# Adjacency in fp16, features in two fp16 parts and a nine-row remainder in all four graph gathers of a four-layer graph network

**Trace summary.** One profiled execution on the slowest core, in us unless ns is written; L12 is line 12 of the kernel. 1 busy time (PEld: TensorE's weight loads), 2 busy tenths in 40 slices (PEclk: granted clock), 3 DMA queues, 4 the chain that ended last, 5 costly groups with the idle time before them and its releaser, 6 DMA issues. The chain is left out here.

```text
span 3423.1 us, 45604 instructions
## 1 busy us (share of the span) xinstructions
PE 2969.2 (87%) x16831; PEld 1873.5 (55%) x16831; DVE 1606.2 (47%) x3322; ACT 1005.0 (29%) x2331; POOL 1169.7 (34%) x1440
## 2 busy tenths in 40 slices
PE   8898999899899989979996956999599968499874
PEld 4543577565567755545544635777256645245553
DVE  8743436733462763566415454222425366531453
ACT  3202235423332632222113323444202225300132
POOL 2020577566367747823202212111003216200032
PEclk9998989899888989989997987999799979799887
DMA  2002345333144524340100005999401049500088
GB/s 58 1 25 80 100 152 152 120 99 102 37 132 143 162 82 122 119 113 31 34 0 25 28 23 218 417 417 413 141 0 39 19 170 338 180 13 0 30 317 272
DMA packets 163439, 421.44 MB, mean 123 GB/s; under 512 B 23576, under 2 KB 75320, under 8 KB 139738
## 3 DMA queue, kind: packets, MB, share of 16 engines
q1 hardware_dynamic: 148715, 368.22, 31.9%
q0 software_dynamic: 12960, 42.48, 3.2%
q10 hardware_dynamic: 1555, 7.95, 0.9%
HBM read 328.43 MB, written 90.15 MB: 122 GB/s over the span
## 5 line engine op out<-in xcount | busy, mean ns | idle before, releaser
L2201 POOL TENSOR_SCALAR raw<-raw 128x512 f32<-128x512 f32 x380 | 253.4, 667 | 1319.0 <-PE ps L405 626.6
L417 PE MATMUL ps<-units,ARENA 128*125 128x512 f16 x2880 | 637.1, 383 | 9.8 <-DVE ARENA L1471 5.3
L405 PE MATMUL ps<-ARENA,units 128*128 128x500 f16 (+1 forms) x2952 | 536.7, 344 | 7.6 <-ACT ARENA L1112 5.4
L417 PEld LDWEIGHTS ps<-units,ARENA 128*125 128x125 f16 x2880 | 391.4, 138 | 250.3 <-DVE X L1933 16.5
L405 PEld LDWEIGHTS ps<-ARENA,units 128*128 128x128 f16 x2952 | 289.8, 98 | 254.3 <-issue 20.0
L1459 DVE TENSOR_TENSOR ARENA<-tmp,ARENA 128x500 f16<-128x500 f32 (+3 forms) x289 | 196.8, 685 | 407.2 <-ACT ARENA L1112 233.3
L373 PE MATMUL ps<-ident,ARENA 125*128 125x125 f32 x560 | 114.8, 360 | 208.6 <-ACT ARENA L1148 57.4
L1111 ACT ACTIVATE tmp<-ps,cols 128x500 f32<-128x500 f32 (+1 forms) x204 | 131.8, 646 | 460.5 <-PE ps L405 448.4
L431 PE MATMUL ps<-ARENA,AT 125*125 125x512 f32 x600 | 258.1, 592 | 1.6 <-DVE ARENA L1577 1.6
L2205 POOL TENSOR_TENSOR AT<-raw,AT 128x512 f16<-128x512 f32 x200 | 237.5, 1188 | 17.0
L2205 POOL TENSOR_TENSOR units<-raw,units 128x512 f16<-128x512 f32 x180 | 222.6, 1237 | 15.3
(11 more groups left out here) (398 smaller groups left out, 4266.3 us busy)
## 6 DMA issues: line engine op xcount, KB each, us to landing
ARENA<-split_d SPq DMA_DIRECT2D x135, 1024.0 KB, 12.0
raw<-in_moe SPq DMA_DIRECT2D x200, 256.0 KB, 3.1
split_d<-AT SPq DMA_DIRECT2D x200, 256.0 KB, 2.5
raw<-in_units SPq DMA_DIRECT2D x180, 256.0 KB, 2.5
ARENA<-split_d SPq DMA_DIRECT2D x27, 1280.0 KB, 8.9
adj_d<-AT SPq DMA_DIRECT2D x1, 5468.8 KB
AT<-adj_d SPq DMA_DIRECT2D x1, 5468.8 KB
rows_d<-ARENA SPq DMA_DIRECT2D x6, 896.0 KB
```

What stands on the lines that cost most here:

```text
L405: ins = pe.matmul(o[:, 0:nt * R], wt, mv_, start=(i == 0), stop=(i == len(steps) - 1))
L417: ins = pe.matmul(o[0:R, :], th(srcT, h, k, t, 1), w(k, g), start=(i == 0), stop=(i == len(steps) - 1))
L2201: pool.tensor_scalar(r, r, WEIGHT_SCALE, 1.0, ALU.mult, ALU.mult).then_inc(sem("pool_step"), 1)
```

**Starting point.**

| what | value |
|---|---|
| median of three runs | 3415.85 us (3414.68 to 3426.74) |
| the profiled execution | 3424.82 us, its span 3423.1 us |
| mean granted TensorE clock | 0.913 of full speed |
| TensorE matmuls (PE) busy | 2969.2 us, 87% of the span |
| TensorE weight loads (PEld) | 1873.5 us, beside the matmuls |
| VectorE / ScalarE / GpSimd busy | 1606.2 / 1005.0 / 1169.7 us |
| `gather_N` (L431), three gathers | 258.1 us of PE |

**Task.**

```python
edge_index = jnp.stack([src, dst])
xn = _layernorm(x, axis=-1)

# layer 0: loops added, both ends scaled by dis = rsqrt(deg)
h = x @ W.T + b
out = jax.ops.segment_sum(norm[:, None] * h[row], col, num_segments=n)

# layer 1: mean over the incoming edges
agg = jax.ops.segment_sum(x[src], dst, num_segments=n)
mean_agg = agg / jnp.maximum(cnt, 1.0)[:, None]
h = mean_agg @ W_l.T + b_l + x @ W_r.T

# layer 2: a sum over the incoming edges, and the node itself
agg = jax.ops.segment_sum(h[send], rec, num_segments=h.shape[0])
x = jax.nn.relu((h + agg) @ W1 + b1) @ W2 + b2

# layer 3: loops added, both ends scaled by dinv = rsqrt(deg)
H = X @ W
msgs = H[src] * norm[:, None]
out = jax.ops.segment_sum(msgs, dst, num_segments=N) + b
```

**Modification.** The adjacency is held as fp16 (ten tiles, half the space), and the features of a gather as a high and a low fp16 part, so one fp32 product becomes two fp16 products into the same bank. Counts over 2048 are not all exact in fp16: what rounding leaves of a row of source counts is held apart (`at_rest`), the source rows with a degree of 2048 or more are ranked and at most nine are selected by one-hot products (`select_at`, `select_x`), and one product of nine rows per output bank (`rest`) adds their remainder. The identity is added while the counts are built, so the node's own term is in the gather; layer 1 subtracts it again in its eviction. The high parts are written by ScalarE and the low ones by VectorE. In the first gather the fp16 tiles lie in Q and K, and ScalarE and VectorE prepare them beside the dense product in front of it. The transposes of layer 1 (features and result) and of layer 2 (features) stand between the target tiles or source tiles of the gather. Layer 2's banks are evicted by ScalarE (high part) and VectorE (low part), with no addition of the features. What is stored and loaded again is the fp16 adjacency with the selected rows.

```diff
--- before.py
+++ after.py
...
+SEL = 9
+MAX16 = 2048
...
-        def at(s, a, b):
...
+        def half_tile(buf, at_word):
...
+            return buf[0:R, at_word:at_word + N // 2].bitcast(F16)
+
+        def at(s, a, b, first=False):
+
+            if not first:
+                tile = half_tile(AT, s * (N // 2))
+            elif s < 8:
+                tile = half_tile(Q, s * (N // 2))
+            else:
+                tile = half_tile(K, (s - 8) * (N // 2))
+            return tile[:, a:b]
...
+        def at_rest(s):
+            return half_tile(AT, s * N)
...
+        def xs(part, t, first=False):
+
+            if not first:
+                tile = AT[0:R, XSEL_END + t * D:XSEL_END + (t + 1) * D]
+            elif t < 7:
+                tile = K[0:R, N + t * D:N + (t + 1) * D]
+            else:
+                tile = AT[0:R, N // 2 + (t - 7) * N:N // 2 + (t - 7) * N + D]
+            return tile.bitcast(F16)[:, part * D:(part + 1) * D]
...
-        adj_d = nc.dram_tensor("adj_d", (R, T * N), F32, kind="Internal").ap()
+        adj_d = nc.dram_tensor("adj_d", (R, SEL_END), F32, kind="Internal").ap()
...
-            def gather_N(src, src_name, name):
+            def select_x(first=False):
+
+                pe.wait_ge(*left("both"))
+                o = bank("both", "x_sel")
+                for k in range(T):
+                    ins = pe.matmul(o[0:SEL, :], sel16[first][:, k, 0:SEL], xs(0, k, first), start=(k == 0), stop=(k == T - 1))
...
+            def select_at(c):
+
+                t0, nt = CH[c]
+                pe.wait_ge(*left("act"))
+                o = bank("act", "at_sel")
+                for k in range(T):
+                    ins = pe.matmul(o[0:SEL, 0:nt * R], sel16[1][:, k, 0:SEL], at_rest(k)[:, t0 * R:(t0 + nt) * R], start=(k == 0), stop=(k == T - 1))
...
+            def gather_N(name, first=False, beside=None):
+
+                banks = []
+
+                def rest(dt):
+                    if dt == 0:
+                        pe.wait_ge(sem("x_sel"), s.more("x_sel", 1))
+                    if first and dt in CHUNK_STARTS:
+                        pe.wait_ge(sem("at_sel"), s.more("at_sel", 1))
+                    pe.matmul(banks[dt][0:R, :], at_sel[first][:, dt * R:(dt + 1) * R], x_sel[first], start=False, stop=True).then_inc(sem("filled_dve"), 1)
...
                 for dt in range(T):
                     pe.wait_ge(*left("dve"))
-                    o = bank("dve", name)
+                    banks.append(bank("dve", name))
                     for k in range(T):
-                        if src_name and dt == 0:
-                            pe.wait_ge(sem(src_name), s.more(src_name, 1))
-                        ins = pe.matmul(o[0:R, :], at(k, dt * R, (dt + 1) * R), nat(src, k), start=(k == 0), stop=(k == T - 1))
-                    ins.then_inc(sem("filled_dve"), 1)
+                        if dt == 0:
+                            pe.wait_ge(sem("xs"), s.more("xs", 1))
+                        for part in range(2):
+                            pe.matmul(banks[dt][0:R, :], at(k, dt * R, (dt + 1) * R, first), xs(part, k, first), start=(k == 0 and part == 0), stop=False)
+                    if dt == 0:
+                        if first:
+                            pe.wait_ge(sem("sel16"), s.more("sel16", 1))
+                        select_x(first)
+                    if first and dt == 1:
+                        pe.wait_ge(sem("at_rest"), s.more("at_rest", T))
+                        select_at(0)
+                        select_at(1)
+                    if dt >= 1:
+                        rest(dt - 1)
+                    if first and dt == 2:
+                        select_at(2)
+                    if beside:
+                        beside(dt)
+                rest(T - 1)
...
                     pe.matmul(psA[b][0:R, 0:a1 - a0], zero16[:, 0:R], iota16[:, a0:a1], start=True, stop=False)
+                    if a0 <= dt * R < a1:
+                        pe.matmul(psA[b][0:R, dt * R - a0:(dt + 1) * R - a0], ident16[0:R, 0:R], ident16[0:R, 0:R], start=False, stop=False, skip_group_check=True)
...
+            def flag_ranks(t):
+
+                if t != 7:
...
+                o = bank("dve", "read_dve")
+                pe.matmul(o[0:R, 0:T], lower16[0:R, 0:R], flag16, start=True, stop=False, skip_group_check=True)
+                for d in range(1, T):
+                    ins = pe.matmul(o[0:R, d:T], all16[0:R, 0:R], flag16[:, 0:T - d], start=False, stop=(d == T - 1), skip_group_check=True)
+                ins.then_inc(sem("filled_dve"), 1)
...
+            gemm_N("YT", lambda k, g: w[:, g, k, :], "hs", between=flag_ranks)
             free(u, "dve")
-            pe.wait_ge(sem("AT"), s.more("AT", 3 * T))
-            gather_N(Y, "hs", "gnn")
+            pe.wait_ge(sem("A16"), s.more("A16", T))
+            gather_N("gnn", first=True)
...
-            transposes_T(lambda t, a, b: nat(M, t, a, b), "xn", "lo_D")
-            pe.wait_ge(sem("adj_back"), 16 * len(PARTITION_CUTS))
-            gather_N(M, None, "agg")
...
+            def transposed_group(src, src_name, c, k):
...
+                    pe.wait_ge(sem(src_name), s.more(src_name, nt))
+                pe.wait_ge(*left("act"))
+                o = bank("act", "lo_D")
...
+                for j in range(nt):
+                    ins = pe.transpose(o[:, j * R:(j + 1) * R], nat(src, t0 + j, k * 128, (k + 1) * 128), ident[0:R, 0:R])
+                ins.then_inc(sem("filled_act"), 1)
...
+            def both_transposes(dt):
+
+                for g in (2 * dt, 2 * dt + 1):
+                    if dt < 6:
+                        transposed_group(M, "normed", g // KC, g % KC)
+                    elif dt < 8:
+                        transposed_group(Y, "agg", 0, g - 12)
+                if dt == T - 1:
+                    for k in range(KC):
+                        transposed_group(Y, "agg", 1, k)
+
+            pe.wait_ge(sem("adj_back"), 16 * ADJ_LOADS)
+            gather_N("agg", beside=both_transposes)
+            for k in range(KC):
+                transposed_group(Y, "agg", 2, k)
             pe.wait_ge(sem("lo_D"), s.more("lo_D", 12))
-            transposes_T(lambda t, a, b: nat(Y, t, a, b), "agg", "lo_D")
...
+            def columns_rest(k):
...
+                for c, (t0, nt) in enumerate(CH):
+                    pe.matmul(columns[k][c][:, 0:nt * R], x_sel[0][:, k * 128:(k + 1) * 128], at_sel[0][:, t0 * R:(t0 + nt) * R], start=False, stop=True)\
+                        .then_inc(sem(f"filled_{COLUMN_RINGS[k]}"), 1)
...
+            for k in range(KC):
+                ring = COLUMN_RINGS[k]
+                columns.append([])
+                for c in range(len(CH)):
+                    pe.wait_ge(*left(ring))
+                    columns[k].append(bank(ring, "agg"))
...
+                for q in range(T):
+                    if k == 0:
+                        pe.wait_ge(sem("xs"), s.more("xs", 1))
+                    if k == 1 and q == 3:
+                        columns_rest(0)
+                    if k % 2 == 1 and q >= 4:
+                        transposed_group(M, "normed", (k // 2 * 6 + q - 4) // KC, (k // 2 * 6 + q - 4) % KC)
+                    for part in range(2):
+                        for c, (t0, nt) in enumerate(CH):
+                            pe.matmul(columns[k][c][:, 0:nt * R], xs(part, q)[:, k * 128:(k + 1) * 128], at(q, t0 * R, (t0 + nt) * R), start=(q == 0 and part == 0), stop=False)
+                if k == 0:
+                    select_x()
+                else:
+                    columns_rest(k)
+            pe.wait_ge(sem("agg"), s.more("agg", 12))
...
-            for k in range(KC):
-                for t0, nt in CH:
-                    pe.wait_ge(*left("dve"))
-                    o = bank("dve", "read_dve")
-                    for q in range(T):
-                        ins = pe.matmul(o[:, 0:nt * R], nat(M, q, k * 128, (k + 1) * 128), at(q, t0 * R, (t0 + nt) * R), start=(q == 0), stop=(q == T - 1))
-                    ins.then_inc(sem("filled_dve"), 1)
-            pe.wait_ge(sem("lo_T"), s.more("lo_T", 12))
...
-            gemm_N("YT", lambda k, g: w[:, g, k, :], "hs3")
+            gemm_N("YT", lambda k, g: w[:, g, k, :], "hs")
             free(u, "dve")
             uses_row()
-            gather_N(Y, "hs3", "gnn")
+            gather_N("gnn")
...
+            def evac_direct(dst, order="c", groups=None):
+
+                for k, (t0, nt) in STEPS[order][slice(*groups)] if groups else STEPS[order]:
...
+            def evac_columns(k):
+
+                for t0, nt in CH:
+                    act.wait_ge(sem(f"filled_{COLUMN_RINGS[k]}"), s.more(f"filled_{COLUMN_RINGS[k]}"))
+                    o = s.bank(COLUMN_RINGS[k])
+                    column_banks.append(o)
+                    act.activation(th("K", 0, k, t0, nt), o[:, 0:nt * R], ACT.Identity).then_inc(sem("hi_D"), s.one("hi_D"))
...
+                            if split:
```

(210 more changed lines are left out.)

72 lines of the change are left out of this document (43 added, 29 removed).

**Outcome.** Faster: a run takes 4.2% less time than it did.

The kernel takes 3278.03 us in the median of four runs (3270.76 to 3283.57), against 3418.76 us before in the same comparison (3414.68 to 3426.74). The ratio is 0.9584, with a 95% interval of 0.9557 to 0.9611: 141 us less. The profiled execution took 3278.56 us, its span is 3276.7 us.

A forecast was written before the change was run, and what follows sets the result against it. TensorE was taken to bound all four gathers. Products' 169 us, less 18, 5.5 and 14, left 131; 4 us in each of two layers made about 139, so 3277 us; expected 3278, between 3256 and 3306.

The forecast's parts named there:

- The products: In the four gathers, each 0.86 us fp32 product becomes two fp16 ones of about 0.217 us: about 169 us less.
- The remainder: On TensorE, selecting features and adding remainders costs 18 us over the gathers, selecting adjacency rows in the first about 5.5.
- New waits for the split features: ScalarE and VectorE split features before the first target tile is through: 2 to 5 us per gather, 14 in all.
- Moving the transposes: In layers 1 and 2, products start on first tiles while the layer norm's last are finished: 4 us gained in each.
- Storing half of the adjacency is off the path: Storing half of the adjacency was claimed to be off the path; no size was given to it.
- The way to the other side: ScalarE and VectorE set every gather's pace, target tiles stay about 8.6 us, kernel about 3440 us; chance of slower 0.01.

**Why the prediction was right, and which of its terms were not.**

The main cause of the 141 us is that a gathered product costs half on TensorE, and that TensorE sets the pace of a gather once its first target tile is through. One fp32 product of 125 x 512 took 0.86 us and two fp16 ones take 0.44 (200 in 43.67 us with nothing between them). When the last gather alone was put back to fp32 products of the same number and shapes (from a slice of the features, without the adjacency), with all the new evictions and splits around it, its stage went from 50.7 to 93.4 us, more than the whole gain in that layer (85.8 to 50.7). When the products of the low feature parts were left out, the four stages lost another 74.6 us. The forecast of 3278 us met a median of 3278.03.

That match is closer than the steps behind it. Four of them are sizes in a sum of 139 us, two are claims of what does not matter:

- *The products, 169 us less.* Right. A gather of fp32 products took 86.0 us, and 200 fp16 products 43.7, with the remainder left out: 42.3 less in three layers. In layer 2, where 60 products take 10.8 us, 84.2 less 43.0 is 41.2. In all 168 us. The Trainium skill ("FP8 and Floating Point Precision", section "TensorE Precision Notes") says that true FP32 takes four passes through the array; the trace agrees, 0.86 us against 0.218 is a factor of 3.9. The page "TensorE: Matmul & The Clock Gate" of the Trainium skill, section "Back-to-back issue gap", gives N/2.4 + 2.5 ns for a single gap, 216 at N = 512, which agrees with 0.218 us, and 131 ns for a sustained stream, which the 200 unbroken products here do not show; the measurement decides.
- *The remainder, 23.5 us given back (18 for selecting and adding, 5.5 for selecting adjacency rows).* Mis-sized: it costs 33.0 us. With all of it taken out the stages of layers 0 to 3 fell by 13.6, 7.1, 5.3 and 7.0 us. The forecast priced every product at the 0.217 us of a dense stream. The selecting products kept to that at full clock (ten in 2.26 us), but a single nine-row product in the midst of 125-row ones costs 0.49 us, by the tile that takes 4.86 us with it and 4.37 without. Few rows make its weight load no shorter: 128 ns, where that of 125 rows took 137. The Trainium skill ("TensorE: Matmul & The Clock Gate", section "LDWEIGHTS (loading the stationary operand)") says that the load goes by columns and not by contraction rows; these two durations agree. What costs the time is that at each change between 125 and nine rows the weight load starts about when its own product does and not during the product before: 0.39 us pass ahead of the load in place of 0.08. Where three nine-row products stand in a row, as in layer 2, this is paid once for the three, and layer 2's 5.3 us are near the 4.7 forecast. In layer 0 another 1.2 us is longer waiting for the layer norm behind the gather (8.83 us with the remainder, 7.67 without).
- *New waits for the split features, 14 us, most of them in the first gather.* The size held, the place was wrong. By what is left over, 141.4 = 168 - 33 + 19 - W gives W = 13 us. In the first gather it is 1.7 us: 45.4 with the remainder out against 43.7 for unbroken products. The rest is in layers 1 and 2. With the transposes outside the gather they waited 9.7 and 15.2 us there, against 6.4 and 11.5 before the change, since VectorE forms low parts between the steps of the layer norm and ScalarE writes each tile twice; for the second reason layer 2's transposes started 1.6 us later (31.2 us of waiting ahead of them, 29.6 before). In the same kernel the first sixty products of layer 2 took 12.3 us and not 10.8, and the transposes behind the gather of layer 1 took 9.1 us and not 7.5. Together these make 13.4 us.
- *Moving the transposes, 8 us gained.* Mis-sized: 19.3 us. With them put back outside, layer 1 took 4.4 us longer, near the 4 forecast, but layer 2 took 14.9 longer. The forecast counted only the overlap of the first products with the norm's last tiles. In layer 2 the norm delivers tiles over 21 us, so that all of its first 60 products ran in that time, and the transposes left a stretch with a granted clock of 0.56 for one of 1.00. The move also hid new waits of the point before.
- *Storing half of the adjacency is off the path.* Nothing contradicts it: neither trace shows an instruction that waits for these transfers. It was not tried by itself.
- *The way to the other side: splitting and eviction set the pace of every tile, 8.6 us each.* Excluded. With half of the products left out, a target tile fell from 4.86 to 2.66 us with no idle time in it.

So the remainder was sized 10 us too cheap and the gain of moving the transposes 11 us too small, and the two cancelled. Either error alone would have moved the kernel to about 3288 or 3267 us, still within the range; that the middle was met is luck, while the large term, the products, was right by itself. The kernel before, too, took 3418.76 us in the comparison, 3 more than the 3415.85 that the forecast started from.

Whole executions varied by about as much as these terms: the unchanged matmuls between the first two gathers took 1331.6 us in the profiled execution after the change, 1340.1 before and 1356.7 with the low parts left out, at granted clocks of 0.94, 0.92 and 0.91. The terms above are therefore read within the stages.

**What to carry to other kernels.**

Where TensorE has no idle time in a stage and the other engines have, the price of its products decides, and a time per product from a dense stretch of the same kernel forecasts it to a few per cent, if the neighbouring products have the same shape. A small product put between large ones is to be priced by what the whole row takes with and without it; several of them in a row cost less each here than single ones. And transposes that wait for a norm lose more than their waits: put products that can begin on the first tiles there, and the transposes later, where the clock is at its full level.

**What the runs showed of the hardware that was not expected.**

A single product with nine rows of contraction and 512 columns costs 0.49 us between products of 125 rows that cost 0.218. The matmuls start 0.31 us (last of 125 rows to the nine-row one), 0.35 and 0.27 us apart where 0.218 is usual, and the weight loads at both changes start about with their own product instead of during the one before. Beside fp32 products it is the same: a tile of ten fp32 products took 9.14 us with one and 8.6 without. Three nine-row products in a row, each into its own bank, took 0.63 us from start to start, and products of 125 rows that selected nine columns kept to 0.226 us each (ten in 2.26), so neither another bank nor few columns brings the loss; it goes with the change in the number of rows. No run varied that number alone, so how few rows bring it is open.
